# An attention and FFN block on Trainium2: where the first batch's FFN normalisation, its gates and the flag load stand in the schedule

**Profiler page.** How to read it: one execution, slowest core, us unless ns; L and a number is a source line. 1 busy time by engine, 2 the same in 40 slices (tenths; PEclk the granted TensorE clock), 3 DMA queues, 4 the chain that set the end, 5 groups by cost and what they waited for, 6 DMA issues and landing times.

```text
span 165.5 us, 2893 instructions; the slowest of 8 cores (163.9 to 165.5 us)
## 1 busy us (share of the span) xinstructions
PE 147.1 (89%) x900; PEld 102.7 (62%) x900; DVE 123.5 (75%) x468; ACT 117.9 (71%) x244; POOL 77.1 (47%) x119
## 2 busy tenths in 40 slices
PE   7998984899889999999999997999999999999920
PEld 6477652785555676675574653475588767788910
DVE  5477979477997898897867977749569539467872
ACT  4757869678869989889797476585555497874810
POOL 7408996697970514233053953517662470302020
PEclk9999999659999999999999999999999999999996
DMA  4798020200207152523320000000000000000102
GB/s 124 215 298 281 5 69 0 63 2 0 63 4 207 33 178 63 169 54 80 116 63 2 4 0 0 0 0 4 0 0 0 0 0 4 0 2 0 63 4 67
DMA packets 4242, 9.26 MB, mean 56 GB/s; under 512 B 897, under 2 KB 2178, under 8 KB 4226
## 3 DMA queue, kind: packets, MB, share of 16 engines
q1 hardware_dynamic: 3218, 5.78, 12.3%
q0 software_dynamic: 576, 2.88, 5.6%
q10 hardware_dynamic: 432, 0.39, 0.9%
HBM read 6.69 MB, written 0.52 MB: 44 GB/s over the span
## 4 chain that ended last, share of the span: by engine, by line
PE 57%; DVE 16%; ACT 11%; issue 8%; POOL 4%; POOLq 1%; DVEq 0%; ACTq 0%
PE banks L681 11%; PE banks L719 8%; PE banks L697 8%; PE banks L752 7%; PE banks L753 6%; PE banks L581 5%; DVE banks L1266 5%; PE banks L617 3%; DVE work L1323 2%; PE banks L569 2%; DVE work L1320 2%; PE banks L575 1%; DVE qrows_all L1328 1%; POOL rstd L403 1%; ACT work L983 1%
## 5 line engine op out<-in xcount | busy, mean ns | idle before, releaser
L1266 DVE CUSTOM_DVE_ANT_0 banks<-banks,later 128x128 f32<-128x128 f32 (+3 forms) x128 | 59.5, 515 | 11.1 <-PE banks L681 10.7
L924 ACT ACTIVATE probs<-banks 128x512 f32<-128x512 f32 (+1 forms) x88 | 45.8, 561 | 6.9 <-PE banks L697 6.5
L681 PE MATMUL banks<-alone_all,qT_all 128*128 128x512 f32 (+1 forms) x88 | 40.6, 465 | 2.2 <-DVE rowmax L1266 1.9
L526 POOL TENSOR_SCALAR_AFFINE_SELECT probs<-probs 128x512 f32<-128x512 f32 x32 | 20.2, 637 | 36.9 <-ACT probs L924 36.8
L697 PE MATMUL banks<-qT_exp,alone_all 128*128 128x128 f32 (+3 forms) x128 | 35.6, 338 | 0.9 <-issue 0.7
L681 PEld LDWEIGHTS banks<-alone_all,qT_all 128*128 128x128 f32 x88 | 17.5, 200 | 18.5 <-DVE rowmax L1266 12.1
L697 PEld LDWEIGHTS banks<-qT_exp,alone_all 128*128 128x128 f32 x128 | 23.6, 202 | 4.4 <-issue 1.9
L719 PE MATMUL banks<-probs,v_sb 128*32 128x128 f32 (+3 forms) x256 | 22.2, 441 | 0.7 <-DVE o_tok L1294 0.4
L1266 DVE DVE_READ_ACCUMULATOR2_ANT rowmax<- 128x1 f32 x128 | 17.7, 138 | 0.0
L403 POOL TENSOR_TENSOR rstd<-veps,neg_half 128x4 f32<-128x4 f32 x6 | 6.5, 1078 | 22.0 <-DVE veps L1189 22.0
L753 PE MATMUL banks<-alone_all,w_hi 128*128 128x512 f32 (+1 forms) x48 | 16.3, 354 | 0.0
(11 more groups left out here) (145 smaller groups left out, 276.6 us busy)
## 6 DMA issues: line engine op xcount, KB each, us to landing
ffn_f<-ffn_w SPq DMA_DIRECT2D x4, 704.0 KB, 8.5
w_hi<-ffn_w POOLq DMA_DIRECT2D x4, 704.0 KB, 5.1
alone_all<-kT_flat SPq DMA_DIRECT2D x28, 64.0 KB, 2.0
out<-x_sb SPq DMA_DIRECT2D x4, 128.0 KB, 2.0
x_sb<-x SPq DMA_DIRECT2D x1, 256.0 KB, 3.0
wqkv<-qkv_w ACTq DMA_DIRECT2D x1, 192.0 KB, 2.9
x_sb<-x ACTq DMA_DIRECT2D x1, 128.0 KB, 2.2
x_sb<-x SPq DMA_DIRECT2D x1, 128.0 KB, 2.9
```

Source lines behind the costliest of these rows:

```text
L526: nc.gpsimd.affine_select(out=diag, in_=diag, compare_op=ALU.is_ge, fill=0.0, base=0, pattern=[[0, PER], [1, P]], channel_multiplier=-1).t ...
L681: nc.tensor.matmul(banks[:, BANK_S + n % SRING, 0:len(heads) * nk], qT_max[:, u % 2, qt * P:nk], kT[:, u % KRING, heads[0]:heads[-1] + 1, ...
L924: nc.scalar.activation(probs[:, kt, heads[0]:heads[-1] + 1, 0:nq], banks[:, BANK_E + n % ERING, 0:len(heads) * nq].rearrange("p (h n) -> p ...
L1266: last = nc.vector.tensor_tensor_reduce(score, score, later[:, (TILES - 1 - qt) * P:], 1.0, MASKED, ALU.add, ALU.max, rowmax[:, b, qt, hea ...
```

**Timings so far.**

| | before |
|---|---|
| median of 3 runs | 168.06 us (167.68 to 179.98) |
| the profiled execution, its own time | 167.44 us |
| span of its slowest core (core 1) | 165.5 us |
| spans of its eight cores | 163.9 to 165.5 us |
| granted TensorE clock of core 1, mean | 0.972 |
| TensorE matmul busy | 147.1 us (89%), x900 |
| VectorE busy | 123.5 us (75%), x468 |
| ScalarE busy | 117.9 us (71%), x244 |
| GpSimd busy | 77.1 us (47%), x119 |
| chain that ended last, by engine | PE 57%; DVE 16%; ACT 11%; issue 8%; POOL 4% |

**Computes.**

```python
x = x + layernorm(attn(layernorm(x)))          # 16 heads of 8, rotary positions, causal softmax
x = x + layernorm(ffn(layernorm(x)))
# attn: qkv = x @ qkv_w.T + qkv_b ; scores = q k^T * scale, causal ; out @ proj_w.T + proj_b
# ffn, all weights ternary, x is 512 tokens x 128 per batch:
h = silu((x @ w1.T) * s1) * ((x @ w2.T) * s2)  # 512 hidden, the "gates"
h = gelu((h @ h1.T) * sh1)
h = gelu((h @ h2.T) * sh2)
y = (h @ w3.T) * s3
# layernorm: (x - mean) / sqrt(var + 1e-5), over the 128 features
```

**Change tried.** VectorE's statistics of `ffn0` move from step 88 to right behind step 85's reduction. The subtraction and scaling, four VectorE instructions before, become two instructions on GpSimd behind its inverse root, at step 85 of its program. The transposes `xt0` move from step 95 to 92, the gates from steps 97, 99, 101, 102 to 94, 96, 98, 100. TensorE waits for the flag and loads it ahead of step 88 instead of behind step 90; the branch stays where it was.

```diff
-ON0_STEP, PROJ0_STEP, Y0_STEPS, XT0_STEP = 66, 71, (74, 75, 76), 95
-GATE_STEPS = (97, 99, 101, 102)
+ON0_STEP, PROJ0_STEP, Y0_STEPS, XT0_STEP = 66, 71, (74, 75, 76), 92
+FFN0_STEP = 85
+GATE_STEPS = (94, 96, 98, 100)
...
+        centred0 = sem("centred0")
...
-                if s == MAX_END:
+                if s == FFN0_STEP:
                     inverse_root("ffn0")
+                    pool.wait_ge(ln_rstd, NORMS.index("ffn0") + 1)
+                    nc.gpsimd.tensor_tensor(xn[:], x_sb[:, 0], meanvar[:, :, 0:1].to_broadcast([P, TILES, D]),
+                                            ALU.subtract).then_inc(centred0, 1)
+                    pool.wait_ge(centred0, 1)
+                    nc.gpsimd.tensor_tensor(xn[:], xn[:], rstd[:].unsqueeze(2).to_broadcast([P, TILES, D]),
+                                            ALU.mult).then_inc(ln_done, 1)
...
-            for s in range(MAIN_STEPS):
+            for s in range(MAX_END):
                 step(s)
-
             pe.wait_ge(flag_made, 1)
+            has_low = pe.value_load(flag[0:1, 0:1], min_val=0, max_val=1)
+            for s in range(MAX_END, MAIN_STEPS):
+                step(s)
+
             for n in range(W_PIECES):
                 pe.wait_ge(w_hi_in[n], 16)
-            has_low = pe.value_load(flag[0:1, 0:1], min_val=0, max_val=1)
             with pe.If(has_low == 0):
...
-                if s == MAX_END:
+                if s == FFN0_STEP:
                     dve.wait_ge(x1_ready, 1)
                     norm_stats("ffn0", x_sb[:, 0])
-                    norm_rows("ffn0", xn, x_sb[:, 0])
```

**Effect.** Run time went up by 2.8%.

The changed kernel takes 172.53 us against 167.87 us, medians of four executions each: ratio 1.0277, 95% interval 1.0211 to 1.0342. Three of its executions took 171.72 to 172.61 us; a fourth took 179.38 us, with two cores of one die at a mean clock of 0.80 and 0.81, and is left out of the ratio, as is one of 179.98 us of the kernel before. It is slower, by about 4.7 us. The profiled execution took 171.72 us.

What follows compares the result with a forecast made beforehand. TensorE was taken to bind from about 104 us. Statistics 1.5 us plus xt 0.8 us, less flag 0.5 us and about 0.8 us given back by earlier gates, made it 1.0 us slower: 169.0 us, range 166.8 to 170.8.

Steps and rivals of the forecast that it cites:

- Only TensorE's idle time ahead of the gates can be won, and every new wait there stays in the time: TensorE binds from about 104 us, busy 3.79 of 3.80 us at the gates, so only earlier idle time counts.
- The statistics delay the last unit's transposes by 1.5 us: Step 90: 1.48 us of VectorE statistics at step 85 make the last unit's transposes come 1.5 us later.
- GpSimd ends near 103.6 us, and step 87's causal zeros wait for it: GpSimd's root and two passes end near 103.6 us; then come the zeros that step 91's product with V needs.
- The transposes of the normalised rows (xn) and the first gate stay where they were: Transposes of xn stay near 105.5 us (105.43 before); the first gate starts near 107.6 us as before.
- TensorE idles 0.8 us for xt, the gates' input, and some 2 us of attention work move behind the first gate: At the first gate TensorE idles near 0.8 us; some 2 us of scores and products move into full stretches.
- The early flag saves 0.5 us: Ahead of step 91's matmul, the 0.73 us gap goes; as the branch stays, 0.5 us is counted.
- The earlier gates give back 0.8 us at 115 to 119 us: Earlier gates give back about 0.8 us in the idle time at 115 to 119 us.
- The sum takes each wait at its length: Over the whole kernel, 1.5 + 0.8 - 0.5, less about 0.8 us, gives 1.0 us slower.

Runs made afterwards that it cites:

- 8 and 8: Kernel before with only xt0 and gates moved early, plus 8 constant transposes ahead of the xn wait and 8 ahead of the xt wait: 169.74 us, ratio 1.0108.

**Why the prediction was wrong.**

The kernel became slower by 4.7 us, and 1.0 us had been forecast: the direction was right, the size not. The cause has two parts, of which the larger was not in the sum at all. (x1 is the input of batch 0's FFN, which GpSimd finishes near 95.8 us; times "behind x1" let kernels be compared.)

- **TensorE's clock, about 2.8 us.** The statistics of `ffn0`, put ahead of the last two maximum reductions, left TensorE without work for 1.7 us near 99 us, where it had waited 0.37 us. Behind that gap the granted clock of one or two of the eight cores fell to 0.50 (1.2 instead of 2.4 GHz), on the profiled one for some 10 us, and the slowest of them sets the time. With 14 transposes of a constant in that gap, and no other change, no core's mean clock was under 0.963 in 7 executions, where each compared execution of the changed kernel had a core at 0.951 or less, and the kernel took 169.73 us instead of 172.53 us. The early gates can do the same by other waits: with them alone, and none of the statistics' gap, the kernel took 172.11 us with a core at 0.950 in every execution.
- **New waits on every core, about 2.0 us.** The stretch from x1 to the output projection of batch 1 (`proj1`) took 25.2 us before and 27.2 us after on the seven cores that kept their clock; TensorE's waits in and just behind it rose from 2.1 to 4.4 us.

Point by point:

- *Only TensorE's idle time ahead of the gates can be won, and every new wait there stays in the time.* This held nearly. In the changed kernel and in three that did parts of the change the stretch grew by 1.1 to 2.0 us where the waits grew by 1.1 to 2.3 us. But a wait of 0.67 us came in behind the gates too, near 117 us.
- *The statistics delay the last unit's transposes by 1.5 us.* This held: they came 1.4 us later (6.92 us behind x1 instead of 5.53 us). With the statistics moved alone the kernel took 170.36 us, ratio 1.0124, and with the gates put back in the changed kernel 170.25 us, ratio 1.0107.
- *GpSimd ends near 103.6 us, and step 87's causal zeros wait for it.* It ended at 103.45 us on core 1, and TensorE waited 0.54 us for the zeros. The prediction named this wait and gave it no term in its sum.
- *The transposes of the normalised rows (xn) and the first gate stay where they were.* This held. The transposes stand 9.61 us behind x1 (9.59 before), the first gate 11.79 us (11.76 before). VectorE and GpSimd had xn ready 1.8 us earlier, 7.7 us behind x1 on core 1 instead of 9.4 us, but TensorE came to it no sooner, held up by VectorE's statistics and by the zeros.
- *TensorE idles 0.8 us for xt, the gates' input, and some 2 us of attention work move behind the first gate.* It idled 1.1 us, and between x1 and the first gate it was busy for 8.1 of 11.8 us instead of 10.1 of 11.8 us.
- *The early flag saves 0.5 us.* The 0.73 us gap ahead of step 91 is gone in every kernel with the early flag load and there in every one without it; the flag was not tried alone.
- *The earlier gates give back 0.8 us at 115 to 119 us.* This step failed, and the trace of the kernel before could have shown it: from its first gate to `proj1`, 13.43 us, TensorE was busy for 13.03 us, so there were 0.4 us to give back and not 0.8. That one wait did go. But the low part of the third gate (what its rounded value leaves over, made by GpSimd) now stood in GpSimd's order ahead of the last causal zeros, and TensorE waited 0.67 us for those. From the first gate to `proj1` took 15.4 us instead of 13.4 us, most of it the work that had moved there. With that part put behind the zeros, in the kernel with its gap filled, the stretch from x1 to `proj1` was 0.57 us shorter on every core.
- *The sum takes each wait at its length.* This is the step that made the forecast wrong. A wait of TensorE was counted at 1 us for 1 us, and what it does to the clock stood in the sum at nothing. With its gap filled the changed kernel measured the sum without that term: 169.73 us against 169.0 us forecast. That miss of 0.7 us is about the size of the 0.8 us that did not come back; the parts behind it went both ways, though, as TensorE's waits on core 1 show:

| term | in the sum | change measured |
|---|---|---|
| statistics | +1.5 us | +1.35 us |
| step 87's causal zeros | none | +0.54 us |
| xt | +0.8 us | +1.08 us |
| flag | -0.5 us | -0.73 us |
| ahead of the transposes of xn | none | -0.17 us |
| behind the first gate | -0.8 us | +0.27 us |
| together | +1.0 us | +2.3 us, where the stretch grew by 2.0 us |

The parts do not add up. The statistics alone lengthen the stretch by 1.3 us, the gates alone by 2.0 us, both with the rest by 2.0 us: with the gates early TensorE waits 1.0 us for xn and 0.7 us at the flag if the statistics are late, and 1.7 us for VectorE and 0.5 us for the zeros if they are early. One set of waits took the place of the other. The times show both parts of the cause: 172.53 us for the whole change and 172.11 us for the gates alone, where the stretch grew by 2.0 us and a fall added up to 3.4 and 2.3 us to it, against 170.36 us for the statistics alone, where it grew by 1.3 us and a fall added 2.05 us.

The Trainium skill, in "TensorE: Matmul & The Clock Gate", section "What's actually happening", says that a gate passes either half or all of the pulses of a 2.4 GHz clock, by how busy TensorE has lately been, and that the monitor behind it does not start in step with the kernel. The traces agree on the levels: the granted clock is 0.50 or 1.00 inside these stretches, with values between only where a row of the windows spans a change, and which core falls differs between executions of the changed kernel (core 3, then 0 and 6, then 2 and 6). That the chance lies in such a monitor's phase was not tried here; that there is no fall without the gap is shown by the fillings.

**What to carry to other kernels.**

A gap on TensorE has two prices: its length, and on an engine that is otherwise full, the clock behind it. With several cores the second is set by the unluckiest one: in all three compared executions of the changed kernel the slowest core was one whose clock had fallen. So look at all cores' clocks, not only at the sum of waits. To learn which price one pays, fill the gap with matmuls that nobody reads: if the time drops and the stage stays as it was on the cores that had kept their clock, it was the clock. And work moved ahead on a side engine only helps if every engine on the way comes to it earlier; here VectorE's and GpSimd's own queues put it in front of what TensorE needed first.

**What the runs showed of the hardware.**

- Half clock followed a single wait of 1.7 us and, in the kernel with early gates alone, waits of 0.7 and 1.0 us with short bursts of work between them: TensorE had been busy for 2.3 to 2.4 of 4.0 us. It did not follow on every core: the wait of 1.7 us stood on all eight cores, and one fell with the whole change and five with the statistics alone. In the kernel before TensorE was busy for 3.50 us from 98 to 102 us and 3.24 us from 102 to 106 us on core 1, down to 2.89 us from 98 to 102 us on others, and no core of the profiled execution fell there.
- A fall cost 1.5 to 3.4 us of stage, more where the half clock was longer: 1.5 us for about 3 us of it and 2.2 to 2.3 us for about 7 us with the gates alone, 2.05 us for about 7 us with the statistics alone (28.57 less 26.52 us), 3.4 us for about 10 us in the changed kernel (30.57 less 27.20 us). Why the half clock lasted longest there was not isolated; a further wait of 0.70 us, ahead of the first gate at 108.06 us, stood inside it.
- A core's mean clock shows a fall only roughly: core 1 of the gates alone fell for about 3 us and has a mean of 0.960, and cores that did not fall have 0.964 and more. So the executions without a profile say less of short falls than the profiled ones.
- The fillings were all transposes. The Trainium skill, same page, section "Part 4: PE-mode transpose", says that transposes do not count as TensorE's activity in the way that matmuls do. Here 14, and 8 and 8, float32 transposes against an identity kept all cores at a mean of 0.961 or more in 15 executions of three kernels, so for this form the measurement goes the other way. The trace calls them MATMUL, like all others, and does not show whether they ran in a mode of their own.
